# A matmul whose result is overwritten, ahead of every score fill for the maxima

### What is the reference?

```python
q = (x @ Wq + bq).reshape(Bb, Tt, H, hd).transpose(0, 2, 1, 3)
k = (x @ Wk + bk).reshape(Bb, Tt, H, hd).transpose(0, 2, 1, 3)
v = (x @ Wv + bv).reshape(Bb, Tt, H, hd).transpose(0, 2, 1, 3)
attn = jnp.einsum('bhqd,bhkd->bhqk', q, k) / jnp.sqrt(jnp.asarray(hd, x.dtype))
...
attn = attn + alibi
...
attn = jnp.where(causal, attn, jnp.finfo(x.dtype).min)
p = jax.nn.softmax(attn, axis=-1)
out = jnp.einsum('bhqk,bhkd->bqhd', p, v).reshape(Bb, Tt, C)
return out @ Wo + bo
```

### What was edited?

At the head of each of the 24 early fills of a batch, after its waits, one bf16 matmul of 128 rows, 128 stationary columns and 512 moving columns writes the first bank of the fill. The fill's first mask matmul then starts that bank anew. The stationary operand is an identity and the moving one the 128 mask columns read four times.

```diff
                             tiles, pair = early_fill(u)
                             pe.wait_ge(s["proj_lo"], level("proj_lo", 2, b, 2 * g + 2))
                             wait_fill_free(b, 2 * k)
+                            mm(fill_ps(2 * k)[:, 0], ident_bf[:], after_bf[:].unsqueeze(1).broadcast_to([P, NT, P]), start=True,
+                               stop=True, skip_group_check=True)
                             for i, t in enumerate(tiles):
                                 at, w = early_columns(t), P * (t + 1)
                                 masked_scores(fill_ps(2 * k), pair, at, (qa[:, g], P * t, w), (ka[:, g], 0, w), AFTER, at + P * t,
```

### What did one profiled run look like?

The page is one execution under the profiler, slowest core; times in us unless marked ns, Lnnn a source line. Parts: engine busy times, 40 slices in busy tenths (PEclk is TensorE's granted clock), DMA queues, the critical chain, the costliest instruction groups (busy, mean ns, idle before and its releaser), DMA issues.

```text
span 1641.7 us, 32507 instructions
## 1 busy us (share of the span) xinstructions
PE 1459.5 (89%) x11178; PEld 871.2 (53%) x11178; DVE 1038.8 (63%) x2269; ACT 856.7 (52%) x1995; POOL 562.6 (34%) x737
## 2 busy tenths in 40 slices
PE   5889999999999868688999999998986999999997
PEld 3444444444444336355555555555545777777775
DVE  4766867668676649646556565565525677667665
ACT  4666666566666522145445454444544545555553
POOL 2655656556565514000000000000001555555555
PEclk9999999999999969559768787787877999999999
DMA  7100000000000000000000000000001000000000
GB/s 143 25 1 1 1 0 0 0 0 0 0 0 1 1 20 1 1 2 4 2 3 3 3 3 3 3 3 3 3 2 50 1 8 6 2 5 6 6 7 13
DMA packets 40258, 13.77 MB, mean 8 GB/s; under 512 B 23440, under 2 KB 39836, under 8 KB 40148
## 3 DMA queue, kind: packets, MB, share of 16 engines
q1 hardware_dynamic: 40148, 12.27, 3.3%
HBM read 9.64 MB, written 2.10 MB: 7 GB/s over the span
## 4 chain that ended last, share of the span: by engine, by line
PE 50%; issue 17%; DVE 16%; POOL 9%; ACT 4%; SPq 1%; DMA 1%; POOLq 0%; ACTq 0%; DVEq 0%
POOL act_lo L687 7%; PE proj_ps L1482 6%; PE proj_ps L1285 6%; PE unit_ps L1379 5%; PE unit_ps L1525 4%; PE proj_ps L1327 4%; PE proj_ps L1287 3%; PE proj_ps L1286 3%; PE unit_ps L1521 3%; DVE negmax L1051 2%; ACT probs L749 2%; DVE negmax L1166 2%; DVE delta L966 2%; PE score_ps L1525 2%; DVE qa L1130 1%
## 5 line engine op out<-in xcount | busy, mean ns | idle before, releaser
L629 POOL TENSOR_TENSOR on_diag<-probs,ident 128x256 f32<-128x256 f32 x256 | 186.7, 729 | 208.0 <-ACT probs L749 205.7
L749 ACT ACTIVATE probs<-unit_ps,negmax 128x128 f32<-128x128 f32 (+3 forms) x352 | 183.7, 533 | 77.0 <-DVE negmax L1051 75.9
L1166 DVE TENSOR_REDUCE negmax<-unit_ps 128x2 f32<-128x768 f32 (+3 forms) x160 | 132.3, 847 | 135.2 <-PE unit_ps L1525 135.2
L687 POOL TENSOR_TENSOR act_lo<-act_s,act_hi 128x512 fp32r<-128x512 f32 x128 | 164.1, 1289 | 144.7 <-ACT act_hi L884 144.5
L851 ACT ACTIVATE pt<-unit_ps 128x256 f32<-128x256 f32 (+1 forms) x192 | 114.4, 632 | 132.4 <-PE unit_ps L1525 129.9
L1051 DVE TENSOR_REDUCE negmax<-unit_ps 128x2 f32<-128x256 f32 (+3 forms) x176 | 141.8, 818 | 55.7 <-PE unit_ps L1379 50.5
L1379 PE MATMUL unit_ps<-k_all,q_all 64*128 64x128 f32 (+3 forms) x704 | 147.5, 497 | 0.0
L1238 DVE TENSOR_TENSOR act_f<-silu,unit_ps 128x512 f32<-128x512 f32 x144 | 97.5, 685 | 76.3 <-ACT silu L900 72.1
L1521 PE MATMUL unit_ps<-sub_bf 32*128 32x96 bf16 (+3 forms) x2816 | 114.7, 218 | 34.7 <-DVE qa L1130 26.3
L612 POOL TENSOR_TENSOR prstd<-pvar,power 128x4 f32<-128x4 f32 x32 | 32.3, 1009 | 329.3 <-DVE pvar L934 328.6
L900 ACT ACTIVATE silu<-unit_ps 128x512 f32<-128x512 f32 x144 | 85.2, 597 | 110.9 <-PE unit_ps L1287 104.4
(11 more groups left out here) (231 smaller groups left out, 3325.1 us busy)
## 6 DMA issues: line engine op xcount, KB each, us to landing
x<-in_L_attn_x SPq DMA_DIRECT2D x8, 256.0 KB, 4.6
out<-x SPq DMA_DIRECT2D x8, 256.0 KB, 2.3
qa<-negmax_rows SPq DMA_DIRECT2D x64, 8.0 KB
w_raw<-in_L_attn_P_q SPq DMA_DIRECT2D x1, 512.0 KB, 5.4
w_raw<-in_L_attn_P_k SPq DMA_DIRECT2D x1, 512.0 KB, 7.3
w_raw<-in_L_attn_P_v SPq DMA_DIRECT2D x1, 512.0 KB, 7.6
po_raw<-in_L_attn_P_o SPq DMA_DIRECT2D x1, 512.0 KB, 4.4
e_raw<-in_L_ffn_Wg SPq DMA_DIRECT2D x4, 128.0 KB, 2.3
```

The source lines that it names most:

```text
L629: nc.gpsimd.tensor_tensor(on_diag[:, u % 2], probs[:, u % NU, :, P * t:P * (t + 1)], ident[:].unsqueeze(1).broadcast_to([P, 2, P]), ALU.mu ...
L687: nc.gpsimd.tensor_tensor(act_lo[:, n % NA, i], (act_s if n else act_f)[:, i], act_hi[:, n % NA, i].bitcast(F32), ALU.subtract).then_inc(s ...
L749: nc.scalar.activation(probs[:, u % NU, i, 0:w], score_units[u % NU][:, i, 0:w], ACT.Exp, bias=negmax[:, t, 2 * c + i:2 * c + i + 1], accu ...
L1166: v.tensor_reduce(negmax[:, t, GH * g + 2 * pair:GH * g + 2 * pair + 2], fill_ps(2 * (SLOTS * g + u))[:, :, at:at + P * (t + 1)], AX_X, AL ...
```

### How fast was the old version?

| what | value |
|---|---|
| median of three runs | 1648.08 us |
| the profiled execution, its span | 1643.52 us, 1641.7 us |
| TensorE busy in the span | 1459.5 us (89%) |
| VectorE, ScalarE, GpSimd busy | 63%, 52%, 34% |
| mask matmuls (L1521), 2816 of them on the unit banks | 114.7 us busy |
| TensorE's waits for VectorE's queries, 700 to 1140 us | 17.9 us in 18 waits of the fills |

### What happened to the run time?

The kernel now needs 6.1% more time.

The kernel after takes 1753.26 us, the median of five runs (1734.49 to 1755.57), against 1648.08 us before: 1.061 times as long, with a 95% interval of 1.057 to 1.066. Just over 100 us were added, more than twice the bare stream of the added matmuls (192 starts 0.23 us apart, 44 us).

The account below looks back on a forecast made before the run. TensorE was taken to bound the kernel; 55 us of clock given back, against 36 us of added matmuls (44 less 8 hidden) and about 3 us at half clock, made 16 us net: 1632 us, between 1606 and 1684 us.

Parts of the forecast that it names:

- TensorE bounds this stage: Where the change acts, TensorE was taken as the bound, nine tenths busy or more in nearly every slice.
- A price of 0.23 us at full clock, 44 us for all: Bare cost on TensorE of the 192 added 512-column matmuls, 0.23 us each at full clock, nearly twice at half.
- 8 us hidden inside the waits for queries: Added matmuls running inside TensorE's 0.96 us waits for VectorE's queries, and near other waits, spare 8 us, leaving 36 us.
- The clock gives back 55 us: Full-height streams at fill heads keep TensorE's clock up: slow time shrinks from 240 to some 75 us, returning 55 us.
- The way to the other side, falls that stay: Clock falls stay, 180 us still slow: 20 us back against some 50 paid, 1678 us; chance of slower 0.43.

### Why was the prediction wrong?

The direction was wrong: 16 us faster was forecast and 105 us slower measured, outside the range. The main cause is the place of the added matmul behind a projection. With the 55 of 192 that stand there alone the kernel took 1704.15 us against 1656.51, 48 us more; with the same 55 a few matmuls earlier, ahead of the projection, it took 1620 us, 36 us less. The other 137 alone cost 7 us. The price of the matmuls, their hiding in a wait and the clock's return were all three wrong.

- **TensorE bounds this stage: held.** Added work and longer waits on it showed in the time; the stage from its first to its last mask matmul went from 546 to 644 us.
- **A price of 0.23 us at full clock, 44 us for all: the first step that failed.** That was the spacing of two full-height matmuls behind one another. Ahead of a fill in row groups one costs 0.32 us at full clock and 0.55 us at half, 55 us for 136 of them. Behind a projection it also ends an overlap: the projection's last matmul uses 4 rows, and the fill used to start 0.01 us behind it and run beside it; now the fill starts 0.75 us behind it at full clock and 1.26 us at half. Net of what the rest of the slot waited anyway, that is 0.40 us where the turn of outputs follows (28 times, 11 us) and 0.74 to 1.25 us where value matmuls follow (21 times in the trace, 3 at full clock and 18 at half, 25 us), so the 44 us came to some 91. The Trainium skill, "TensorEngine Tiling (Array Packing)", section "Key Properties", says that different tiles work in parallel and that a change of tiling mode drains the engine. The trace agrees with the first (0.01 us) and fits the second (0.32 us ahead of a fill against 0.23 us between full-height neighbours).
- **8 us hidden inside the waits for queries: failed.** VectorE forms the queries after the maxima of the fill that the matmul delays, so the wait did not absorb it but grew, from 0.96 to 1.31 us; with the waits ahead of the value bias the growth is 29.6 - 22.9 + 11.1 - 8.0 = 10 us.
- **The clock gives back 55 us: failed, though in part right.** Away from projections the matmuls do help the clock: with these 137 alone, the time that all other work spent at half clock fell from 262 to 222 us. Those behind projections undo it: with the 55 alone the time at half clock was 344 us, about 314 without their own part (27 of them at half clock, which I estimate at 1.1 us each, 30 us), with 28 falls of the clock instead of 15. In the kernel after, the two nearly cancel, and nothing comes back: 335 us, about 276 without the 59 us that its added matmuls, or the waits for a projection's end ahead of them, spend there (21 behind projections at 1.26 us, 59 others at 0.55 us).
- **The way to the other side, falls that stay: the nearest to what happened.** It had the clock's return too small as the reason and came to 1678 us; it lacked the lost overlap, and the falls did not stay but went from 15 to 26.

As a sum over the profiled executions: 55 us ahead of the 136 fills elsewhere, 36 us behind projections and 10 us of longer waits make 101 us; shorter waits for maxima (6.4 to 1.8 us) and longer ones ahead of the output projection (1.4 to 4.6 us) nearly cancel, and the stage grew by 98 us. The 55 us elsewhere are the largest term, but alone those 137 matmuls lengthened the stage by only 23 us, as the clock gave back; with the 55 behind projections beside them it did not. That more falls come without a longer wait was shown with 24 matmuls behind key projections alone: waits as before, 22 falls instead of 15, 33 us slower. A longer wait alone, of 1.3 us and with no added matmul, brought 19 falls and 11 us.

Open: why the clock falls more often with matmuls behind projections. With the 24 alone, each of the 22 falls came before any added matmul behind its wait had started, so the overlap lost right behind that wait did not make it fall. In the profiled executions the two parts add up (69 us for the 55 and 23 us for the 137, against 98), in the medians they do not (48 and 7 against 105). The timed executions of the kernel after were mostly at a lower clock (0.861 to 0.866) than the profiled one (0.875), and no trace shows where those differ. Nor does a trace show where the 36 us come from that the 55 gain ahead of the projection: the only traced execution of that kernel took 1643.42 us, with a stage of 554 us against 546 before. The higher granted clock of its faster runs, 0.899 to 0.910 against 0.871 to 0.883, is what there is.

### What carries over to other kernels?

Before adding a matmul, look at what starts beside its neighbours: a timeline of start times tells it, where a mean duration hides it. One matmul of full height between two that used different rows cost both its stream and their overlap here (the second started 0.75 us behind the first instead of 0.01). Try work that is added to hold a clock at more than one place: the same stream cost 48 us between a projection's 4-row matmul and the fill that ran beside it, and gained 36 us ahead of the projection, whose first matmul is of full height anyway. And a wait hides added work only if what ends the wait does not depend on it; follow the other engine's order before counting on it.

### What did the runs show of the hardware?

- Every fall of the granted clock in this stage came within a few microseconds of a wait of TensorE, but the wait's length does not decide alone. Waits of 0.95 to 0.98 us for queries that began at full clock were followed by a fall in 13 of 20 cases before, and in 17 of 19 with the 24 matmuls behind key projections, always ahead of the next added matmul.
- Once at half clock, TensorE stayed there for more than 10 us while its records show it busy nearly without a break (in the kernel before, from 923 to 936 us, a granted clock of 0.50 and 12.8 of 13 us busy). The Trainium skill, "TensorE: Matmul & The Clock Gate", section "Part 1: The HAM clock gate (the "warmup" mystery)", says that the throttled state is the default and that activity releases it. The falls behind waits agree with it; the 13 us at half clock along a nearly unbroken row of records show that an engine that is busy by the profile does not get its clock back at once. With 137 matmuls of 512 columns the other work spent 40 us less at half clock, with 192 of 32 columns the stage spent 370 us there against 262.
- A full-height matmul of 512 columns ahead of a projection cost 0.13 us at full clock, less than its own stream of 0.23 us: without it, the projection's second matmul starts 0.33 us behind the first, 0.10 us more than the next one (0.23 us), and with it the two starts are 0.42 us apart, 0.46 us from the added one on; part of the stream lies in that slack.
